# A product of zeros in the delta rule's masking wait: one edit to a decoder layer on one Trainium2 core

## The chip, the cores and the metric

The kernel runs on one core of a Trainium2 chip. The metric is the device time of one execution in microseconds (us), and lower is better. The engines are named as in the profile: PE is TensorE's matrix products and PEld its weight loads, DVE is VectorE, ACT is ScalarE, POOL is GpSimd and SP is SyncE, which here only issues DMAs. PEclk is the share of TensorE's full clock that was granted: 1.00 is 2.4 GHz and 0.50 is 1.2 GHz.

## The reference

The reference is one decoder layer on x of 32 batches, 128 positions and 128 channels. A layer norm is followed by a gated mixture of four branches: a short and a long causal filter, the values themselves, and a **delta rule**. Then come a masked cross-attention with 16 heads and a soft mixture of 64 experts, each added to x. All of it is in 32-bit floats.

The delta rule has 4 heads of 32 channels and cuts the 128 positions into 4 chunks of 32. With the chunk's inverted triangle folded into u and w, it does for each chunk:

```python
def step(S, inp):
    q_i, k_i, u_i, w_i = inp
    attn = where(incl_lower, q_i @ k_i.T, 0)
    u_adj = u_i - w_i @ S
    o_i = q_i @ S + attn @ u_adj
    return S + k_i.T @ u_adj, o_i
```

## The kernel before

The kernel is a row of stages with a barrier between them. Each stage writes one program for each engine, and the engines meet at semaphores only. The change lies in the stage `delta_rule` (line 562), which follows the stage of the inverses and the long filters.

The stage keeps no running state. For a batch it forms all Gram products between keys and keys and between keys and queries, masks them, and solves the 4 chunks one after the other, so that each chunk subtracts the masked products with the chunks before it. To keep the engines busy it works on a skewed front: in step s it handles chunk 0 of batch s, chunk 1 of batch s-1, chunk 2 of batch s-2 and chunk 3 of batch s-3 together. So 32 batches take 35 solving steps (s = 0 to 34), and the outputs of batch s-4 are made in step s. Four steps form the body of a loop on TensorE and SP; the first four and the last eight steps are written out.

In one step the work is:

- **TensorE** runs `rest(s)` (line 674: 24 products at line 682, after the masked Grams and the y of the steps before), `outputs(s)` (line 686: 32 products at line 692), `solve(s)` (line 696: 32 products at line 704, after VectorE's subtraction), and then `grams(s+1)` (line 665: 8 products at line 670). The Grams have one buffer of four PSUM banks, so `grams(s+1)` waits until VectorE has masked the Grams of batch s. The order is that of the program: TensorE's queue can't run `rest` ahead of `grams`. Each f32 product stands in the trace as two matmuls.
- **VectorE** subtracts `p_rest` from the scaled values (line 753), masks the Grams (line 759, which waits for the Grams and for the outputs of the step before), and then does one reduction of a later stage (lines 766 to 772).
- **ScalarE** copies the outputs out (line 727), copies the solved y of the four chunks (line 731, four instructions), and in every third step squares a branch (line 737).
- **GpSimd** clears the buffers of inverses and y (lines 647 and 648, which raise the semaphore `zeros`), clears the edges of the values (lines 649 and 650), and then scales the values batch by batch (line 658).
- **SP** waits for both of the clears that raise `zeros`, and then issues the loads of keys and queries (line 622) and of the inverses (line 629).

PSUM holds the Grams (4 banks), `p_rest`, `p_solved` and `p_out` (one bank each).

```python
for h in range(NH):
    mm = pe.matmul(p_g[:, h, 0:2 * S], kq[rows(h), u, 0:S], kq[rows(h), u, :], ...)
...
if run:
    solve(s, v, i)
if there(s + 1) and (not isinstance(s, int) or s + 1 < B):
    grams(s + 1, (v + 1) % 2, R // 2 * i + (v + 3) // 2)
```

Of the kernel before, what the change touches and what calls it, by code (L numbers as in the profile page):

```python
# [6 lines left out]
BF16 = mybir.dt.bfloat16  # L7
# [41 lines left out]
def bc(ap, shape):  # L49

    return ap.broadcast_to(shape)


def at(tile, b):

    n = len(tile.shape) - 2
    t = tile[(slice(None), bass.ds(b, 1)) + (slice(None),) * n]
    return t.squeeze(1)
# [241 lines left out]
def rows(n):  # L300
    return slice(n * CH, (n + 1) * CH)
# [260 lines left out]
def delta_rule(nc, io, g):  # L562
# [5 lines left out]
    def there(b):  # L568
        return not isinstance(b, int) or 0 <= b < B

    def steps(engine, step):

        for s in range(R):
            step(s, s, 0)
        with engine.Fori(1, B // R - 1) as i:
            for v in range(R):
                step(R * i + v, v, i)
        for s in range(B - R, B + R):
            step(s, s % R, s // R)

    with Memory(nc) as m:
# [4 lines left out]
        z = m.sb("z_rest", [128, NH, DH])  # L586
        p_g = m.ps("p_grams", (128, NH, 512))
        p_r, p_y, p_o = m.ps("p_rest"), m.ps("p_solved"), m.ps("p_out")
        kq_in = [m.sem("kq_in0"), m.sem("kq_in1")]
        vp_done, gram_done, ntp_done, out_done, taken = (  # L590
            m.sem(n) for n in ("vp_done", "gram_done", "ntp_done", "out_done", "delta_taken"))
# [17 lines left out]
        def after(engine, sem, n):  # L609

            if not isinstance(n, int) or n > 0:
                engine.wait_ge(sem, n)

        with nc.Block() as block:
            @block.sync
            def _(sp):
                sp.wait_ge(zeros, 2)

                def keys(b, u):

                    after(sp, gram_done, b - 1)
                    sp.dma_start(kq[:, u, :], at(g.qkv, b)[:, 0:2 * D]).then_inc(kq_in[u], 16)

                def inverses(s, v):

                    after(sp, y_mm, s - R + 1)
                    for n in range(NCH):
                        if there(s - n):
                            sp.dma_start(xinv[rows(n), v, :, n * CH:(n + 1) * CH],
                                         io.inv[bass.ds(s - n, 1), :, rows(n), :].squeeze(0).rearrange("h p i -> p h i"))\  # L630
                              .then_inc(inv_in[v], 16)

                def step(s, v, i):
                    if not isinstance(s, int) or s + 2 < B:
                        keys(s + 2, v % 2)
                    if not isinstance(s, int) or s + 3 <= LAST:
                        inverses(s + 3, (v + 3) % R)

                keys(0, 0)
                keys(1, 1)  # L640
                for s in range(3):
                    inverses(s, s)
                steps(sp, step)

            @block.gpsimd
            def _(pool):
                pool.memset(xinv[:, :, :, :], 0.0).then_inc(zeros, 1)
                pool.memset(y[:, :, :, :], 0.0).then_inc(zeros, 1)
                pool.memset(skew[:, 0:NCH - 1, :], 0.0).then_inc(vzeros, 1)
                pool.memset(skew[:, B:B + NCH, :], 0.0).then_inc(vzeros, 1)  # L650
                pool.wait_ge(vzeros, 2)
                pool.sem_inc(vp_done, 1)
                with pool.Fori(0, B // 2) as i:
                    for u in range(2):
                        b = 2 * i + u
                        pool.wait_ge(vp_done, b + 1)
                        for n in range(NCH):
                            ins = pool.tensor_tensor(at(skew, b + n)[rows(n), :].rearrange("p (h d) -> p h d", d=DH),
                                                     at(g.qkv, b)[rows(n), 2 * D:3 * D].rearrange("p (h d) -> p h d", d=DH),
                                                     bc(at(g.beta, b)[rows(n), :].unsqueeze(2), [CH, NH, DH]), ALU.mult)  # L660
                        ins.then_inc(vp_done, 1)

            @block.tensor
            def _(pe):
                def grams(b, u, turns):

                    pe.wait_ge(kq_in[u], 16 * turns)
                    after(pe, ntp_done, b)
                    for h in range(NH):
                        mm = pe.matmul(p_g[:, h, 0:2 * S], kq[rows(h), u, 0:S], kq[rows(h), u, :],  # L670
                                       start=True, stop=True, skip_group_check=True)
                    mm.then_inc(gram_done, 1)

                def rest(s, v):

                    pe.wait_ge(ntp_done, min(s, B) if isinstance(s, int) else s)
                    pe.wait_ge(y_done, NCH * s - 1)
                    for h in range(NH):
                        for n in range(1, NCH):
                            if there(s - n):  # L680
                                w = (v - n) % R
                                mm = pe.matmul(p_r[rows(n), h * DH:(h + 1) * DH], ntp[:, w, h, rows(n)], y[:, w, h, :],
                                               start=True, stop=True, skip_group_check=True)
                    mm.then_inc(r_mm, 1)

                def outputs(s, v):

                    pe.wait_ge(y_done, NCH * s)
                    pe.wait_ge(taken, s - R + 1)
                    for h in range(NH):  # L690
                        for n in range(NCH):
                            mm = pe.matmul(p_o[rows(n), h * DH:(h + 1) * DH], ntp[:, v, h, S + n * CH:S + (n + 1) * CH],
                                           y[:, v, h, :], start=True, stop=True, skip_group_check=True)
                    mm.then_inc(out_done, 1)

                def solve(s, v, i):

                    loads = v + 1 + NCH * i if not isinstance(s, int) or s < B else v + 1 + NCH * (i - 1) + NCH - 1 - v
                    pe.wait_ge(inv_in[v], 16 * loads)
                    after(pe, y_done, NCH * s)  # L700
                    pe.wait_ge(z_done, s + 1)
                    for h in range(NH):
                        for n in range(NCH):
                            mm = pe.matmul(p_y[rows(n), h * DH:(h + 1) * DH], xinv[:, v, h, rows(n)], z[:, h, :],
                                           start=True, stop=True, skip_group_check=True)
                    mm.then_inc(y_mm, 1)

                def step(s, v, i):
                    run = not isinstance(s, int) or s <= LAST
                    if run and (not isinstance(s, int) or s):  # L710
                        rest(s, v)
                    if there(s - R):
                        outputs(s, v)
                    if run:
                        solve(s, v, i)
                    if there(s + 1) and (not isinstance(s, int) or s + 1 < B):
                        grams(s + 1, (v + 1) % 2, R // 2 * i + (v + 3) // 2)

                grams(0, 0, 1)
                steps(pe, step)  # L720

            @block.scalar
# [1311 lines left out]
```

## Time and profile before

| what | value |
|---|---|
| median of 3 runs | 1425.39 us (1424.4 to 1426.01) |
| the profiled execution | 1425.58 us, span 1423.4 us |
| TensorE products | 1163.4 us busy, 82% of the span |
| VectorE | 1024.6 us, 72% |
| ScalarE | 714.9 us, 50% |
| GpSimd | 361.8 us, 25% |
| mean granted TensorE clock | 0.876 |

The span is the time from the first to the last instruction of the profiled execution; 2.2 us of its time lie around it. Busy time of products is modelled to their ends, so a busy PE is not a full array. A timeline row gives the start, the time, the engine, the line, what is written from what, and in brackets how long the engine was idle before it and what released it.

### The profile page before, as it was taken

Reading aid. Unit: us, or ns where it says so; the run is one execution under the profiler, and the core shown is the slowest. Engines: PE = TensorE matmul, PEld = TensorE weight load, DVE = VectorE, ACT = ScalarE, POOL = GpSimd, SP = SyncE. Lnnn points to the kernel's source line nnn. Section 1 sums busy time; section 2 is a strip of 40 time slices with the busy share of each in tenths; the row PEclk is TensorE's granted clock in tenths of the full one; section 3 lists DMA queues with packets and bytes.
Section 4 is the critical chain, followed back from the end, with each engine's and each line's share of the span. In section 5 each row is a group of like instructions: output and inputs, shape, how many; then the busy total and the mean of one; then the engine's idle time right before and its main releaser. Section 6 shows DMA issues by size and latency. Waiting matters only on the chain. (4 is left out here: it accounts for less than half of the span.)

```text
span 1423.4 us, 28392 instructions
## 1 busy us (share of the span) xinstructions
PE 1163.4 (82%) x9292; PEld 693.5 (49%) x9292; DVE 1024.6 (72%) x1697; ACT 714.9 (50%) x2161; POOL 361.8 (25%) x404
## 2 busy tenths in 40 slices
PE   3996738577719966999999967888888779999998
PEld 2663413255516753555555532333333245666667
DVE  4443449577755794777777749999999667777776
ACT  1334427344433533888888846666666233323320
POOL 0222310473000000000000007888888700000000
PEclk9997559655559965999999989999999989999999
DMA  3000259322120020000000050000000000000000
GB/s 100 0 0 8 35 170 339 132 55 51 42 73 1 1 60 1 1 0 0 0 0 0 0 178 0 0 1 0 0 0 0 0 1 0 9 8 7 7 13 17
DMA packets 66779, 46.73 MB, mean 33 GB/s; under 512 B 38177, under 2 KB 61857, under 8 KB 66209
## 3 DMA queue, kind: packets, MB, share of 16 engines
q1 hardware_dynamic: 61490, 40.35, 9.8%
q10 hardware_dynamic: 5088, 3.55, 0.8%
q0 software_dynamic: 144, 2.10, 0.3%
q8 instruction: 33, 0.54, 0.2%
q14 instruction: 24, 0.20, 0.0%
HBM read 35.49 MB, written 6.29 MB: 29 GB/s over the span
## 5 line engine op out<-in xcount | busy, mean ns | idle before, releaser
L1359 ACT ACTIVATE exp_scores<-p_score,neg_score_max 128x128 f32<-128x128 f32 x512 | 182.8, 387 | 10.2 <-DVE neg_score_max L1412 10.2
L1865 ACT ACTIVATE exp_t<-p_comb 128x512 f32<-128x512 f32 x128 | 76.5, 597 | 166.4 <-PE p_comb L1824 166.4
L1596 PE MATMUL p_slots_in<-logits,x_slots_in 128*128 128x512 f32 x256 | 134.1, 615 | 29.5 <-ACT x_slots_in L1661 22.5
L1833 PEld LDWEIGHTS p_y<-slots_out,exp_t 128*128 128x128 f32 x1024 | 130.8, 192 | 38.3 <-issue 30.9
L1588 PE MATMUL p_logit<-phi_t,x_slots_in_t 128*128 128x512 f32 x256 | 134.1, 613 | 1.3 <-ACT logits L1642 0.8
L1822 PE MATMUL p_comb<-x_t,phi_t 128*128 (+1 forms) x256 | 131.1, 594 | 2.2 <-POOL slot_sel L1812 2.2
L1833 PE MATMUL p_y<-slots_out,exp_t 128*128 128x128 f32 x1024 | 131.2, 275 | 0.0
L1547 POOL TENSOR_TENSOR logits<-logits,slot_max 128x2048 f32<-128x2048 f32 x32 | 116.5, 3641 | 52.5 <-DVE neg_expert_max L1685 28.4
L1685 DVE TENSOR_REDUCE neg_expert_max<-logits 128x32 f32<-128x2048 f32 x32 | 119.1, 3722 | 0.0
L1557 POOL TENSOR_TENSOR logits<-logits,dispatch_sums 128x2048 f32<-128x2048 f32 x32 | 116.5, 3643 | 0.0
L1359 ACT ACTIVATION_READ_ACCUMULATOR exp_scores<-p_score,neg_score_max 128x1 f32 x512 | 116.1, 227 | 0.0
L1893 DVE TENSOR_TENSOR exp_t_sum<-exp_t_sum,exp_t 128x512 f32<-128x512 f32 x112 | 77.3, 690 | 51.7 <-ACT exp_t L1865 51.2
L1642 ACT ACTIVATE logits<-p_logit 128x512 f32<-128x512 f32 x128 | 75.6, 593 | 52.4 <-PE p_logit L1588 50.6
L1649 ACT ACTIVATE logits<-logits 128x1024 f32<-128x1024 f32 x64 | 67.2, 1053 | 52.7 <-POOL logits L1547 52.7
L1412 DVE TENSOR_REDUCE neg_score_max<-p_score 128x4 f32<-128x512 f32 x128 | 82.5, 687 | 15.1 <-PE p_score L1252 15.1
L1596 PEld LDWEIGHTS p_slots_in<-logits,x_slots_in 128*128 128x128 f32 x256 | 44.5, 192 | 97.4 <-issue 49.3
L262 PE MATMUL p_qkv<-wtap,hst_taps 128*128 128x384 f32 x256 | 90.6, 498 | 0.2 <-DVE hst_taps L214 0.2
L1881 DVE TENSOR_TENSOR exp_t<-exp_t,inv_combine_sum 128x512 f32<-128x512 f32 x128 | 85.5, 686 | 0.3
L1682 DVE TENSOR_REDUCE slot_max<-logits 128x64 f32<-128x2048 f32 x32 | 71.6, 2236 | 15.6 <-ACT logits L1642 15.5
L1249 PE MATMUL p_score<-k_members,q_t 32*128 32x512 f32 x256 | 75.0, 663 | 2.3 <-ACT q_t L1343 2.3
L1690 DVE TENSOR_REDUCE dispatch_sums<-logits 128x64 f32<-128x2048 f32 x32 | 73.0, 2281 | 2.4 <-POOL logits L1557 2.4
L1588 PEld LDWEIGHTS p_logit<-phi_t,x_slots_in_t 128*128 128x128 f32 x256 | 46.1, 193 | 49.6 <-issue 36.6
(250 smaller groups left out, 2237.1 us busy)
## 6 DMA issues: line engine op xcount, KB each, us to landing
toeplitz<-in_fir_taps SPq DMA_DIRECT2D x16, 1024.0 KB, 10.4
kt_qt_b<-qkv SPq DMA_DIRECT2D x32, 128.0 KB, 2.0
expert_w<-in_expert_w SPq DMA_DIRECT2D x1, 4096.0 KB, 16.3
x_res<-in_x SPq DMA_DIRECT2D x4, 512.0 KB, 11.2
scratch_blocks<-diag_blocks SPq DMA_DIRECT2D x32, 64.0 KB, 1.8
low<-scratch_blocks SPq DMA_DIRECT2D x1, 2048.0 KB, 7.8
scratch_inv<-inv POOLq DMA_DIRECT2D x1, 2048.0 KB, 6.7
inv_blocks<-scratch_inv SPq DMA_DIRECT2D x128, 16.0 KB, 1.7
```

Source lines behind the costliest of these rows:

```text
L262: mm = pe.matmul(p_qkv[u][:, 0:384], hst[:, u, j:j + S], wtap[:, j, :], start=j == 0, stop=j == CK - 1)
L1359: ins = act.activation(e[:, u, h, :], p_s[k][:, j * S:(j + 1) * S], ACT.Exp, bias=nmx[:, u, h:h + 1], accum_out=sm[:, u, h:h + 1])
L1412: dve.tensor_reduce(nmx[:, u, 4 * k:4 * k + 4], p_s[k][:, :].rearrange("p (j s) -> p j s", j=4), AX.X, ALU.max, negate=True).then_inc(max_ ...
L1547: pool.tensor_tensor(by_slot(lg, w), by_slot(lg, w), bc(mxd[:, r, :].unsqueeze(2), [128, NE, PS]), ALU.subtract).then_inc(sub_done, 1)
L1557: pool.tensor_tensor(by_slot(lg, w), by_slot(lg, w), bc(sd[:, r, :].unsqueeze(2), [128, NE, PS]), ALU.mult).then_inc(dn_done, 1)
L1588: pe.matmul(p_l[q % 2][:, :], xt[:, u, :], g.phi[:, 512 * q:512 * q + 512], start=True, stop=True).then_inc(log_mm, 1)
L1596: mm = pe.matmul(p_x[q][:, :], xs[:, (v - USE) % 2, :], lg[:, (v - USE) % NL, 512 * q:512 * q + 512], start=False, stop=True, skip_group_c ...
L1685: dve.tensor_reduce(nmc[:, u, :], lg[:, v, :].rearrange("p (n s) -> p s n", s=PS), AX.X, ALU.max, negate=True).then_inc(nmc_done, 1)
L1822: pe.matmul(p_c[k % NC][:, :], g.phi[:, 128 * k:128 * k + 128], x3.rearrange("p b s -> p (b s)"), start=True, stop=False, skip_group_check ...
L1833: mm = pe.matmul(p_y[u][:, j * D:(j + 1) * D], ec[:, u, k, j * S:(j + 1) * S], g.yt[:, k, :], start=k == 0 and j == 0, stop=k == ET - 1, s ...
L1881: dve.tensor_tensor(ec[:, u, k, :], ec[:, u, k, :], rc[:, u, :], ALU.mult).then_inc(norm_step, 1)
L1893: add.mark(dve.tensor_tensor(acc[:, u, :], acc[:, u, :], ec[:, u, k, :], ALU.add))
```

## The change

One more PSUM bank `p_idle` and one more buffer `idle` (128 partitions, 512 elements of bf16) are taken. GpSimd clears the buffer ahead of its other clears. TensorE waits once for that, ahead of all its work of the stage. Behind the solve of each of the 35 steps it runs one bf16 product of 128x128 weights with 512 columns, all zeros, into `p_idle`. Nothing reads `p_idle`.

```diff
+        idle, p_idle = m.sb("idle_zeros", [128, 512], BF16), m.ps("p_idle")
+        idle_zero = m.sem("idle_zero")
...
             @block.gpsimd
             def _(pool):
+                pool.memset(idle[:, :], 0.0).then_inc(idle_zero, 1)
                 pool.memset(xinv[:, :, :, :], 0.0).then_inc(zeros, 1)
...
                     if run:
                         solve(s, v, i)
+                        pe.matmul(p_idle[:, :], idle[:, 0:128], idle[:, :], start=True, stop=True)
                     if there(s + 1) and (not isinstance(s, int) or s + 1 < B):
                         grams(s + 1, (v + 1) % 2, R // 2 * i + (v + 3) // 2)
...
+                pe.wait_ge(idle_zero, 1)
                 grams(0, 0, 1)
```

## Rows read from the trace of the kernel before

**Rows 1.** Page, part 2: granted clock in 40 slices of 35.6 us, in tenths.

```profile
PEclk9997559655559965999999989999999989999999
```

**Rows 2.** Window of the stage: length, busy us by engine, granted clock, DMA share, GB/s.

```profile
290.00:386.00 96.00, 74.17 (x2447) 52.04 (x2450) 67.60 (x77) 44.34 (x138) 34.16 (x87) 0.50 0.21 51
```

**Rows 3.** Timeline of one step in the middle of the stage.

```profile
322.58 0.29 DVE L753 TENSOR_TENSOR z_rest<-delta,p_rest 128x128 f32<-128x128 f32 x1 [0.96 <-PE p_rest L682]
...
323.01 1.22 DVE L759 TENSOR_TENSOR masked_grams<-p_grams,const 128x1024 f32<-128x1024 f32 x1
323.01 0.65 PE L704 MATMUL p_solved<-z_rest,inv_blocks 128*32 128x32 f32 x32
323.72 1.15 ACT L731 ACTIVATE y_solved<-p_solved 32x128 f32<-32x128 f32 x4 [0.51 <-PE p_solved L704]
324.15 1.21 DVE L772 TENSOR_REDUCE branch_sumsq<-branch_squares_a 128x32 f32<-128x1024 f32 x1
...
324.38 1.24 PE L670 MATMUL p_grams<-kt_qt_b 32*128 32x256 f32 x8 [0.71 <-DVE masked_grams L759]
...
325.54 0.49 PE L682 MATMUL p_rest<-y_solved,masked_grams 128*32 128x32 f32 x15
...
325.98 0.64 PE L692 MATMUL p_out<-y_solved,masked_grams 128*32 128x32 f32 x29
...
326.75 1.23 DVE L759 TENSOR_TENSOR masked_grams<-p_grams,const 128x1024 f32<-128x1024 f32 x1
```

**Rows 4.** Waits of the whole stage: total us, times, longest us.

```profile
PE p_grams L670 <- DVE masked_grams L759: 21.2, 31, 0.7
```

**Rows 5.** Timeline of the stage's start.

```profile
265.56 1.80 POOL L647 MEMSET inv_blocks<- 128x2048 f32 x1 [7.46 <-POOLq L78]
...
267.30 0.52 POOL L648 MEMSET y_solved<- 128x512 f32 x1
...
267.85 1.21 SPq L622 DMA_DIRECT2D kt_qt_b<-qkv  x2
...
269.99 1.24 PE L670 MATMUL p_grams<-kt_qt_b 32*128 32x256 f32 x8 [12.35 <-DMA kt_qt_b<-qkv]
```

**Rows 6.** Cross-attention, clock 0.50: bf16 products (timeline; lines, mean ns), f32 weight load (lines).

```profile
556.93 0.13 PEld L1252 LDWEIGHTS p_score<-mask_bias,ident_bf 128*128 128x128 bf16 x2 [1.50 <-issue]
556.93 1.03 PE L1252 MATMUL p_score<-mask_bias,ident_bf 128*128 128x512 bf16 x2
...
L1252 PE MATMUL p_score<-mask_bias,ident_bf 128*128 128x512 bf16 x4 | 2.1, 620 | 0.0
...
L1271 PEld LDWEIGHTS p_in_proj<-xn_ctx_t,xwk 128*128 128x128 f32 x2 | 0.5, 333 | 0.0
```

**Rows 7.** Timeline of a step without Grams, near the stage's end.

```profile
388.35 0.56 PE L682 MATMUL p_rest<-y_solved,masked_grams 128*32 128x32 f32 x19 [1.05 <-ACT y_solved L731]
```

**Rows 8.** Windows of other stages, columns as in the window above.

```profile
554.00:561.50 7.50, 6.58 (x16) 2.43 (x17) 2.51 (x4) 4.84 (x20) 0.29 (x1) 0.50 0.00 0
530.00:542.00 12.00, 9.20 (x34) 7.13 (x34) 8.15 (x23) 4.65 (x9) 0.00 (x0) 0.50 0.00 1
425.10:428.40 3.30, 3.20 (x4) 1.18 (x4) 0.88 (x6) 3.00 (x4) 0.00 (x0) 0.50 0.08 15
428.50:450.00 21.50, 20.98 (x166) 15.02 (x165) 9.43 (x17) 6.33 (x10) 0.00 (x0) 1.00 0.00 1
208.00:210.00 2.00, 1.93 (x16) 0.63 (x16) 2.00 (x6) 0.00 (x0) 0.00 (x0) 0.50 1.06 358
210.00:214.00 4.00, 2.40 (x23) 0.82 (x20) 4.00 (x10) 1.32 (x3) 0.00 (x0) 1.00 0.99 373
821.00:824.40 3.40, 1.69 (x36) 1.33 (x37) 1.58 (x4) 3.40 (x18) 0.00 (x0) 1.00 0.00 0
824.50:827.80 3.30, 3.28 (x17) 2.75 (x15) 2.49 (x6) 0.00 (x0) 0.00 (x0) 0.50 0.00 0
```

**Rows 9.** Cross-attention timeline: the same four score products at clock 0.50 and 1.00.

```profile
554.92 2.08 PE L1249 MATMUL p_score<-k_members,q_t 32*128 32x512 f32 x4 [1.14 <-ACT q_t L1343]
...
602.05 1.13 PE L1249 MATMUL p_score<-k_members,q_t 32*128 32x512 f32 x4
```

## The prediction
> **What bounds the kernel now.** I read the clock's row of the page first. It is near full for most of the span, and about half in three places; the slices from about 263 to 398 us, which are the delta rule's, are one of them [rows 1]. The window from 290 to 386 us says it sharply: the granted clock is 0.50, the lower level of 1.2 GHz, through all of it, while the products are busy for 74.17 of 96.00 us, or 77% [rows 2]. So TensorE is neither idle nor fast here.
>
> The timeline of one step shows what sets the pace [rows 3]. Masking starts at 323.01 and again at 326.75, so a step takes 3.74 us. In between lies one ring: masking (1.22 us), the Grams of the next batch from 324.38 (0.15 us behind the masking's end), `rest` from 325.54, the outputs from 325.98 to 326.62, and the next masking 0.13 us later. The solve hangs beside it: it runs from 323.01 to 323.66, while VectorE masks, and TensorE then waits until the Grams' buffer is read. That wait is 0.71 us in this step, and 21.2 us in 31 waits over the stage [rows 4], a mean of 0.68. This is the hole into which the product is put. From the Grams' start to the next masking TensorE carries the ring for 2.37 us of 3.74, so what its clock is worth here is large; what the hole is worth by itself is nothing, because nothing needed for the ring is late in it.
>
> **The buffer and its clear.** One GpSimd clear more stands ahead of the two that SP waits for. SP's first load is issued at 267.85 us, right behind the end of the clear of y at 267.82, and the first Grams start at 269.99 with TensorE waiting for that load [rows 5]. So the new clear lies on the path once, with everything of the stage behind it: SP's queue, ScalarE's wait for the same semaphore, and GpSimd's own edge clears and scaling. No clear of bf16 stands in the trace. The nearest row is the clear of the same number of elements in f32, 0.52 us; if bytes counted, it would be half, 0.26 us. I take 0.5 us, by the same count of elements. The wait of TensorE for this clear costs nothing: it ends about 1.8 us ahead of the clears that the first load waits for, and TensorE would sit idle there anyway.
>
> **The product at the present clock.** The cross-attention runs this form at the lower clock: two bf16 products of 128x512 take 1.03 us together and 0.62 us each, as they overlap, and their two weight loads 0.13 us [rows 6]. So one product takes TensorE between 0.52 us (half of the pair) and 0.62. Put behind the solve's modelled end without any overlap, a load of 0.13 us and a product of 0.62 make 0.75 us, against a hole of 0.71 [rows 3]. Overlapped with the solve's tail, as the narrow products of one step overlap one another, it is done 0.1 to 0.3 us early. I take nothing for it. What hides it is the masking; if that cover were gone, it would be 0.5 to 0.7 us in each of 31 steps. The last four solves have no Grams behind them: there TensorE waits 1.05 us for y ahead of `rest` [rows 7], which hides the product too. The solve's own semaphore is raised by its last product, ahead of the new one, so ScalarE's copies of y don't move. SP's loads follow the Grams and the solve, and move with them only. The spare bank has no reader.
>
> **The clock.** The product is there to make TensorE busier. If the clock stays at 0.50, the sum is only +0.5 us. If it goes to 1.00, the ring shortens. No row of the stage shows it at full clock, so I go by the nearest rows. They speak on both sides [rows 8]. From 425.1 to 428.4 us four full-height products ran end to end at 0.50 and the clock was 1.00 from 428.5. From 208 to 210 sixteen narrow products (128 rows by 32 columns) ran back to back, and the clock was 1.00 from 210. Against these, from 530 to 542 full 128x128 products with holes between them were busy for 9.20 of 12.00 us and the clock stayed at 0.50; and from 554 to 561.5, busy for 6.58 of 7.50 us, it stayed too.
>
> That last stretch is the one most like the changed step: narrow f32 products (32 rows by 512 columns, 2.08 us [rows 9]), and behind them dense bf16 products of just the added form, two for each such group where the change puts one into 3.74 us. With the product of 0.52 to 0.62 us the stage's products would be busy for about 91% to 94% of the time (77% plus 0.52 to 0.62 in 3.74), beside 88% there. And the 0.71 us hole is only partly filled, with narrow work on both sides of it. So I take the lower clock as the likelier.
>
> The Trainium skill (Trainium Kernel Development and Optimization, section Performance Expectations) calls matmul busy time a bad measure of how full TensorE is, as matmuls are pipelined. The stretch from 554 us agrees so far, being 88% busy at half clock; by that sentence the added busy time says little, and the sum stays at +0.5 us.
>
> **The sum.** The profiled execution took 1425.58 us, 0.19 over the median of the runs. Added: 0.5 us of clear, 0 for 31 products behind the masking, 0 for 4 behind y. That is 1426.1 on the profiled execution's scale, 1425.9 on the median's. A measurement of this kernel can tell about 0.2% (2.9 us) from no change, so this is no change.
>
> **Rival one: the clock rises, and the stage gets shorter.** For it speaks the stretch at 208 us, where narrow products sufficed [rows 8], and that the hole is TensorE's longest rest in a step. What it would be worth: the same four score products take 2.08 us at 0.50 and 1.13 at 1.00 [rows 9], a ratio of 0.54. Of the ring's 2.37 us on TensorE, the Grams' 1.24 alone would give back 0.57 us; all of it 1.08. VectorE's own work in a step is 0.29 + 1.22 + 1.21 = 2.72 us [rows 3], which caps the gain at 1.02: VectorE is then the next bound. So 0.57 to 1.02 us a step, and I take 0.8, the middle, as fixed waits between engines don't shrink. Over 31 masked steps that is 25 us (18 to 32): 1401 us (1394 to 1408). The Trainium skill (TensorE: Matmul & The Clock Gate, section What's actually happening) says that the throttled state is the default and that activity releases it, by how busy the array has been of late. That rule is this rival, without a size for it in this kernel.
>
> It may also rise only at times: from 821 to 824.4 us the products were busy for half of the time at 1.00 and the clock was 0.50 behind it, while from 210 to 214 they were busy for 60% and it was 1.00 throughout [rows 8]. A full-clock step of 2.94 us would hold 2.88 us of old products (77% of 3.74) and 0.62 of the new one, both times 0.54, so 1.9 us, about 65%. If it holds for about half of the stage, the time is near 1413 us.
>
> **Rival two: the product holds up the Grams, and the kernel is slower.** Place: the same hole. Point from which it decides: load and product, counted from the solve's end, over 0.71 us. If the weights can't be loaded while the solve's narrow products are in the array, and take as long as an f32 load of this size at this clock, 0.333 us [rows 6], it is 0.95 us, 0.24 over; 31 times that is 7.4 us, 1433.4 us with the clear. With the bf16 load of 0.13 us it is 0.04 over, 1.2 us, 1427.1. The middle, about 1430 us, is this rival's time. Against it: 0.24 needs that nothing overlaps, while in this step `rest` and the outputs do overlap.
>
> That the edit does nothing at all to the clock because its operands are zeros is no case with a time of its own: it gives the forecast's.
>
> **How the numbers follow.** The clock stays: 0.64, 1425.9 us (1424.5 to 1428). It rises and holds: 0.20, 1401 us. It rises at times: 0.08, about 1413 us. The product is in the way: 0.08, about 1430 us. Cases of over 0.2% faster are 0.28, within 0.2% 0.64, slower 0.08. The range goes from 1401 to 1428.5: it leaves out the lower half of the full rise (0.10) and most of the slow case (0.06).
>
> **What would show it.** Right: the window of the stage at 0.50, a step still of 3.74 us, the Grams still 0.15 us behind the masking's end, the wait of `p_grams` for the masking shortened by the product but still there, and the first load of keys 0.5 us later. The clear would be wrong if it took 0.26 us or less; rival two would show as Grams that no longer wait for VectorE, with steps over 3.74 us. The forecast falls if the clock's row in these slices goes above 0.50: then steps of about 2.9 us follow, with VectorE's wait for `p_rest` (0.96 us in rows 3) shrinking to little.

## The result, and the profile after

The changed kernel takes 1406.15 us (median of 4, 1401.05 to 1409.57) against 1425.7 us: a ratio of 0.9854, 95% interval 0.9824 to 0.9885. It is 1.5% faster, and the likeliest case of the prediction, no change, did not come. The profiled execution is the slowest of the four, 1409.57 us, with a span of 1407.7. (The ratio of one experiment below, e8, leaves out its one execution of 1426.74 us, which is the one that was profiled.)

The page's row of the clock, to be laid beside [rows 1]: the delta rule's slices, the eighth to the eleventh, now read 6, 8, 9, 7 where they read 6, 5, 5, 5.

```profile
PEclk9997559689769956999999979999999989999999
```

Windows of the same profile (length, busy us of PE, PEld, DVE, ACT and POOL, granted clock, DMA share, GB/s), to be laid beside [rows 2]. The clock stays at 0.50 in the first 16 us of the stage, is mostly at 1.00 from 290 to 320, and fully from 320 until 368; the last steps, which have no Grams, run at 0.50 again, although each has its product. At the full clock the recorded products are busy for 65% of the time, but 34 of the 35 added ones are missing from this profile's records; in e6 below, which records them all, it is 22.46 of 30 us, or 75%, close to the 77% of before. VectorE is busy for 91%. The last row is the whole stage, from its first Grams to the first square of the next stage: 108.6 us, where the kernel before took 129.3.

```profile
270.00:286.00 16.00, 12.04 (x305) 7.86 (x301) 11.67 (x14) 7.05 (x21) 12.31 (x32) 0.50 0.28 67
290.00:320.00 30.00, 18.83 (x956) 14.66 (x957) 25.62 (x31) 16.32 (x52) 23.04 (x60) 0.94 0.27 63
320.00:350.00 30.00, 19.51 (x1023) 15.17 (x1034) 27.33 (x31) 18.11 (x56) 10.51 (x27) 1.00 0.28 70
368.50:378.00 9.50, 4.46 (x184) 3.97 (x186) 4.44 (x6) 5.02 (x16) 0.00 (x0) 0.50 0.01 3
...
269.40:378.00 108.60, 69.62 (x3169) 53.31 (x3203) 89.69 (x103) 59.16 (x184) 49.47 (x126) 0.86 0.24 58
```

One step at the full clock in the timeline, as [rows 3] for before (lines stand two to five lower in the file). The profile holds one record of the added product itself, but its weight load in each of the 35 steps.

```profile
333.01 1.23 DVE L764 TENSOR_TENSOR masked_grams<-p_grams,const 128x1024 f32<-128x1024 f32 x1
...
333.15 0.46 PE L707 MATMUL p_solved<-z_rest,inv_blocks 128*32 128x32 f32 x32 [0.28 <-DVE z_rest L758]
...
333.54 0.10 PEld L719 LDWEIGHTS p_idle<-idle_zeros 128*128 128x128 bf16 x1
...
334.38 0.71 PE L673 MATMUL p_grams<-kt_qt_b 32*128 32x256 f32 x8 [0.77 <-DVE masked_grams L764]
...
335.02 0.36 PE L685 MATMUL p_rest<-y_solved,masked_grams 128*32 128x32 f32 x15
...
335.60 0.29 DVE L758 TENSOR_TENSOR z_rest<-delta,p_rest 128x128 f32<-128x128 f32 x1 [0.24 <-PE p_rest L685]
...
335.90 1.23 DVE L764 TENSOR_TENSOR masked_grams<-p_grams,const 128x1024 f32<-128x1024 f32 x1
```

The step is 335.90 - 333.01 = 2.89 us, where it was 3.74. TensorE's part of the ring, from the Grams' start to the next masking, is 1.52 us where it was 2.37: the whole gain of 0.85 us lies there. The Grams took 1.24 us and take 0.71; VectorE's wait for `rest` was 0.96 and is 0.24. The Grams still start 0.14 us behind the masking's end.

The start of the stage and one early step, at the lower clock. The new clear takes 0.52 us ahead of the others (the first load is issued at 267.13). The one recorded product takes 0.61 us and ends at 275.58, 0.06 us behind the start of the Grams, which still come 0.15 us behind the masking's end at 275.37. So in this step, which has no outputs yet, it fits into the hole at this clock, and only just; a full step has more room (see the part on why the prediction was wrong).

```profile
264.38 0.52 POOL L649 MEMSET idle_zeros<- 128x512 bf16 x1 [7.46 <-POOLq L78]
...
267.13 1.22 SPq L624 DMA_DIRECT2D kt_qt_b<-qkv  x2
...
274.15 1.22 DVE L764 TENSOR_TENSOR masked_grams<-p_grams,const 128x1024 f32<-128x1024 f32 x1
...
274.97 0.61 PE L719 MATMUL p_idle<-idle_zeros 128*128 128x512 bf16 x1
...
275.52 1.24 PE L673 MATMUL p_grams<-kt_qt_b 32*128 32x256 f32 x8
```

### The profile page after: what moved, and what is told of

Its sections match the earlier page's. It is cut to its first block and busy times, and to the rows that moved or that the text cites. A ratio compares the mean times of both kernels' runs of the same rounds, so it can differ in the third digit from the quotient of the medians.

```text
span 1407.7 us, 28405 instructions
## 1 busy us (share of the span) xinstructions
PE 1138.0 (81%) x9268; PEld 679.2 (48%) x9327; DVE 1025.1 (73%) x1697; ACT 714.9 (51%) x2161; POOL 362.5 (26%) x405
## 6 DMA issues: line engine op xcount, KB each, us to landing
toeplitz<-in_fir_taps SPq DMA_DIRECT2D x16, 1024.0 KB, 10.2
```

## The experiments

Each experiment alters the changed kernel. Line numbers differ by a few lines.

**e1, the clear alone.** The product is taken out; the bank, the buffer, its clear and the wait stay.

```diff
-                        pe.matmul(p_idle[:, :], idle[:, 0:128], idle[:, :], start=True, stop=True)
```

> Leaves out the 35 products of zeros and keeps the bank, the buffer, its clear and TensorE's wait for it. Theory A (the whole gain is the full clock in the delta rule, which only the products bring): the granted clock is 0.50 from 263 to 398 us, a step takes 3.74 us, and the time is that of before plus 0.5 us, about 1426. Rival B (the gain comes from the shift of the stage's start or of the memory's layout): about 1406 without any product.

Measured: 1426.46 us, ratio 1.0001 (0.999 to 1.0012); the clock is 0.50 through the stage, as in this window (columns as above). From the first filter product to the first Grams it is 62.5 us, against 62.4 in the changed kernel and 61.9 before. So rival B is out: without the product there is no gain, and the clear costs some 0.6 us.

```profile
290.00:320.00 30.00, 23.33 (x772) 16.37 (x772) 21.09 (x25) 13.94 (x44) 23.04 (x59) 0.50 0.22 54
```

**e2, 128 columns; e8, 256 columns.** Only the number of columns changes (below: e2).

```diff
-                        pe.matmul(p_idle[:, :], idle[:, 0:128], idle[:, :], start=True, stop=True)
+                        pe.matmul(p_idle[:, 0:128], idle[:, 0:128], idle[:, 0:128], start=True, stop=True)
```

> The product behind each solve has 128 columns in place of 512, about 0.1 us of TensorE at the lower clock in place of 0.43. Theory A1 (how much dense work is added decides): the clock stays at 0.50 through the stage or nearly so, steps of 3.74 us, 1425 to 1427. Rival A2 (any instruction in the masking wait breaks TensorE's rest and is enough): steps of 2.89 us at 1.00 for most of the stage, 1401 to 1410.

Measured: 1425.73 us, ratio 0.9998 (0.9989 to 1.0008). The window of the stage (columns as above) is busier than before, 83%, at the same half clock: not every instruction in the wait is enough. A2 is out, and A1 stands so far. (The product's row takes 0.29 us, where the expectation had 0.1.)

```profile
290.00:320.00 30.00, 24.94 (x783) 17.13 (x780) 21.11 (x24) 13.95 (x43) 23.26 (x60) 0.50 0.23 55
```

> The product has 256 columns, half of the added ones. By the order of the sizes it lies between 128 columns, which left the clock at 0.50 and the time at 1425.7, and 512, which raised it. If it raises the clock at all, then later in the stage and with dips: 1408 to 1422, the stage in 112 to 126 us. If not: 1425 to 1427, the stage in 129 to 130 us.

Measured: four executions of 1403.01 to 1407.4 us and one of 1426.74, ratio 0.9861 (0.9843 to 0.9879). The profile is of that one. It shows the clock at 0.50 in the whole stage, which takes 129.2 us as before:

```profile
269.70:398.90 129.20, 107.83 (x3203) 71.75 (x3203) 89.64 (x103) 59.25 (x185) 49.65 (x126) 0.50 0.20 48
```

Neither form of the expectation fits. With half the product one and the same program came out both ways: as fast as the changed kernel, or not helped at all. A profile of one of the other four wasn't taken, but their mean granted clock over the span, 0.908 to 0.912 against 0.876 in this one, is that of the changed kernel (0.907 to 0.911). So it is by this mean that they are taken to have had the full clock in the stage.

**e3, a narrow product; e5, a low product.** The same 512 columns move, through 32 of the 128 columns of weights in e3, and through 32 of the 128 rows in e5.

```diff
-                        pe.matmul(p_idle[:, :], idle[:, 0:128], idle[:, :], start=True, stop=True)
+                        pe.matmul(p_idle[0:32, :], idle[:, 0:32], idle[:, :], start=True, stop=True)
...
+                        pe.matmul(p_idle[:, :], idle[0:32, 0:128], idle[0:32, :], start=True, stop=True)
```

> The product has weights of 128 rows by 32 columns, a quarter of the array's width, with the same 512 columns moved: the same time on TensorE. Theory C (only the time in which TensorE streams counts): the clock rises as in the changed kernel, steps of 2.89 us, 1401 to 1410. Rival D (a full-width array counts): the clock stays at 0.50, steps of 3.74 us, about 1426.

Measured: 1408.13 us, ratio 0.9862 (0.9846 to 0.9878), with steps of 2.89 us from the ninth on. Its stage first at 0.50, then at 1.00:

```profile
270.00:286.00 16.00, 13.26 (x305) 7.41 (x301) 11.83 (x15) 7.22 (x21) 12.28 (x32) 0.50 0.28 66
290.00:320.00 30.00, 23.10 (x937) 14.97 (x937) 24.95 (x30) 15.79 (x51) 23.04 (x60) 0.82 0.26 62
320.00:350.00 30.00, 20.70 (x1003) 13.80 (x1003) 27.52 (x32) 18.40 (x57) 10.52 (x27) 1.00 0.28 70
```

> The product reads 32 of the 128 rows, with 128 columns of weights and the same 512 columns moved: the same time on TensorE, a quarter of the array's height. Theory G (the height of a product counts for the clock, its width does not, which would say why the cross-attention's 32-row products of before left it at 0.50): the clock stays at 0.50 through the stage, steps of 3.74 us, about 1426. Rival C (any streaming time counts): steps of 2.89 us for most of the stage, 1401 to 1410.

Measured: 1428.02 us, ratio 1.0011 (0.9997 to 1.0025). The timeline gives the product 0.60 us, where the full one and the narrow one take 0.61, and the Grams 0.14 us behind the masking as ever; the window has TensorE busy for 92% of the time, more than in any other run here, at half clock:

```profile
290.00:320.00 30.00, 27.48 (x796) 17.11 (x790) 21.16 (x25) 13.99 (x43) 23.27 (x60) 0.50 0.22 54
```

```profile
319.61 1.23 DVE L764 TENSOR_TENSOR masked_grams<-p_grams,const 128x1024 f32<-128x1024 f32 x1
320.20 0.10 PEld L719 LDWEIGHTS p_idle<-idle_zeros 32*128 32x128 bf16 x1
320.20 0.60 PE L719 MATMUL p_idle<-idle_zeros 32*128 32x512 bf16 x1
...
320.98 1.24 PE L673 MATMUL p_grams<-kt_qt_b 32*128 32x256 f32 x8 [0.18 <-DVE masked_grams L764]
```

What follows: of two products with the same time on TensorE, the one of full height and a quarter of the width brought the full clock, the one of full width and a quarter of the height did not. Theory C (any streaming time) falls with e5, D (full width) with e3, and G stands in that the height counts. That the width has no effect at all is not shown: in e3's profile the clock rises only at about 301 us, where it rises at 285.5 to 286.8 us in the three profiles with the full product in the steps and nothing else added (the changed kernel, e9, e10). Zeros are enough for the rise; other operands were not tried.

**e4, a burst alone; e9, the product in the first 16 steps alone.** Does the product wake the clock, or hold it?

```diff
                 pe.wait_ge(idle_zero, 1)
+                for _ in range(12):
+                    pe.matmul(p_idle[:, :], idle[:, 0:128], idle[:, :], start=True, stop=True)
...
                         solve(s, v, i)
-                        pe.matmul(p_idle[:, :], idle[:, 0:128], idle[:, :], start=True, stop=True)
```

> Twelve products of zeros once, at the stage's start, while TensorE waits for the first load of keys and queries; none in the steps. Theory E (the products in the steps are needed to hold the clock too): the clock is 1.00 ahead of the first Grams, falls within some steps and is 0.50 for most of the stage; 1420 to 1426. Rival F (the stage holds the full clock by itself once it has it, since it is shorter then): 1.00 through the stage, steps of 2.9 us from the start, 1400 to 1403.

Measured: 1424.18 us, ratio 0.9988 (0.9977 to 0.9998). TensorE is busy without a break for 4 us, then the clock is 1.00 for the first Grams and two short steps (2.78 and 2.77 us from masking to masking), and 0.50 for the rest:

```profile
264.00:268.00 4.00, 4.00 (x10) 1.36 (x9) 0.00 (x0) 0.00 (x0) 3.38 (x6) 0.50 0.11 37
268.60:275.40 6.80, 4.08 (x114) 2.41 (x112) 5.59 (x8) 3.20 (x9) 5.21 (x14) 1.00 0.29 67
275.50:384.00 108.50, 84.02 (x2784) 59.06 (x2784) 76.61 (x88) 49.39 (x154) 43.98 (x112) 0.50 0.22 53
```

Those first steps have no outputs yet, so e9 asks the same of the full steps: TensorE's loop is split, with the product in its first half.

```diff
+                for lo, hi, on in ((1, 4, True), (4, B // R - 1, False)):
+                    with pe.Fori(lo, hi) as i:
+                        for v in range(R):
+                            step(R * i + v, v, i, on)
```

> The product stands in the first 16 of the 35 steps only; the last 19 have none. Theory H (the products are needed to hold the full clock, not only to wake it): the clock falls to 0.50 within some steps behind the sixteenth, steps go from 2.89 back to 3.74 us, the stage takes 117 to 122 us in place of 108.6, and the time is 1414 to 1420. Rival F (once awake the shorter steps hold it without the product): steps of 2.89 us to the end, the stage in 108 to 109 us, 1401 to 1410.

Measured: 1414.26 us (1411.1 to 1420.41), ratio 0.9909 (0.9885 to 0.9933), and 119.2 us for the stage. In the profile the clock falls at about 324 us, in the second step that has no product, and the steps go from 2.89 back to 3.74 us. In that same step TensorE waits 1.90 us for a load of keys and queries (the first row is from the timeline, the others are windows):

```profile
325.43 1.24 PE L673 MATMUL p_grams<-kt_qt_b 32*128 32x256 f32 x8 [1.90 <-DMA kt_qt_b<-qkv]
...
287.00:324.00 37.00, 23.86 (x1248) 18.34 (x1255) 33.69 (x39) 21.33 (x68) 28.29 (x74) 1.00 0.27 65
324.50:376.00 51.50, 39.62 (x1307) 27.78 (x1309) 35.16 (x40) 23.12 (x71) 7.41 (x19) 0.50 0.22 53
```

Theory E holds. H fits as far as this profile goes: the full clock was lost without the product and did not come back in the 51.5 us that were left, while the changed kernel, with its products, got it back some 3.5 us after its dip. But the load wait stands beside the fall as a second possible trigger, and the profile is of the slowest of the four executions. The fastest, 1411.1 us, has a mean clock of 0.904 against 0.890; over the two spans that is some 271 us at 0.50 in place of 312 (an estimate from these means, as 0.50 and 1.00 are the levels that the windows show). So it probably kept the full clock for a good while without products. All four are slower than every execution of the changed kernel. So the product pays in the later steps too, unless the split of the loop costs that much by itself, which was not run alone; that every single step needs it is not shown.

**e6, burst and steps; e7, two products a step.** Both try to get the full clock from the stage's start.

```diff
                 pe.wait_ge(idle_zero, 1)
+                for _ in range(12):
+                    pe.matmul(p_idle[:, :], idle[:, 0:128], idle[:, :], start=True, stop=True)
```

> The twelve products at the stage's start and the one in each step together. If the steps' products hold the clock that the burst wakes: 1.00 from about 268 us to the stage's end, steps of 2.9 us or less from the first, the stage from its first Grams to the next stage's first square in 103 to 105 us in place of 108.6, and 1397 to 1405 in all. Rival (in the first steps, which have no outputs yet, TensorE has too little to do and the clock falls again): 0.50 from about 275 to 286 or 300 us, 107 to 110 us for the stage, 1404 to 1410.

> Two products behind each solve. If more dense work wakes the clock earlier and keeps it: at 1.00 from about 276 us with no dip, 104 to 107 us for the stage, 1398 to 1406. Rival (two no longer fit into the masking wait, 0.71 us at the lower clock, and hold up the Grams): steps of 3.9 us or more until the clock rises, or steps over 2.89 us behind it, no better than 1406.

Measured: e6 1407.7 us (ratio 0.9879, 0.9852 to 0.9907), e7 1404.86 us (0.9857, 0.983 to 0.9883): neither can be told from the changed kernel. e7's clock is 1.00 from 272 us until 368 without a break; e6's is 1.00 from 271, dips from 281.5 to 288 and falls at 367. Both need 107.7 to 107.8 us for the stage, one less than the changed kernel. So e6 goes by its rival. e7 has the clock and the time of its first form, but the stage and the longer steps of its rival: at the full clock most of its steps with outputs take 2.88 to 3.16 us and two 3.56 and 3.68, so what the early rise gives is partly lost again. In two of them the Grams start 0.33 and 0.15 us behind the masking's end (310.34 and 313.41):

```profile
309.11 1.23 DVE L765 TENSOR_TENSOR masked_grams<-p_grams,const 128x1024 f32<-128x1024 f32 x1
...
310.67 0.71 PE L673 MATMUL p_grams<-kt_qt_b 32*128 32x256 f32 x8 [0.43 <-DMA kt_qt_b<-qkv]
312.19 1.22 DVE L765 TENSOR_TENSOR masked_grams<-p_grams,const 128x1024 f32<-128x1024 f32 x1
...
313.56 0.71 PE L673 MATMUL p_grams<-kt_qt_b 32*128 32x256 f32 x8 [0.23 <-DVE masked_grams L765]
```

By the profile the Grams that come 0.33 us behind wait for a load of keys and queries, not for the second product; so the rival has the longer steps right, but these rows don't show its cause. Of e6's masked steps two take 4.55 and 4.30 us; in both TensorE stops in the middle of a row of products (0.68 and 1.23 us), as in the long step that is told of below.

**e10, the changed kernel again.** No edit.

> The changed kernel once more, for more executions: it raised the clock in each of the four so far, and half of its product did not in one of five. If 512 columns are safely enough, all executions lie between 1400 and 1412 us. If the rise hangs on where the stage falls beside the clock's own time, as with half the product, one or more of ten lie at 1423 to 1430.

Measured: 1405.01 us, four executions of 1404.51 to 1405.23, ratio 0.985 (0.983 to 0.9871). All eight executions of the changed kernel have had the gain; eight are too few to say always.

## Why the prediction was wrong

**The clear: right.** Taken at 0.5 us, measured at 0.52 by its row and some 0.6 by the distance to the first Grams. One reading beside it was off and cost nothing: TensorE's wait for it ends some 2.2 us ahead of the first load (264.90 and 267.13 us), not 1.8, as two clears follow it.

**The product in the hole: right.** I let it be done 0.1 to 0.3 us early. In the step without outputs it ends, by its row, only as the Grams start. In a full step at the lower clock there is the room I gave it: in e6 it ends at 286.15 us, and the Grams, which still wait for the masking, start 0.16 us later.

```profile
285.54 0.61 PE L719 MATMUL p_idle<-idle_zeros 128*128 128x512 bf16 x1
...
286.31 1.24 PE L673 MATMUL p_grams<-kt_qt_b 32*128 32x256 f32 x8 [0.17 <-DVE masked_grams L766]
```

The changed kernel's steps at the lower clock are those of before: 3.49 to 3.51 us without outputs and 3.74 with them. Rival two (in the way of the Grams) is out. The step without Grams hides the product too.

**The clock: wrong, and this is the step that failed.** The prediction took the lower clock as the likelier, because the stretch from 554 to 561.5 us [rows 8] looked most like the changed step and stayed at 0.50; measured, the clock was 1.00 from about 286 us, and a step at that clock was 0.85 us shorter. I matched it by two things: its busy share and its dense products. e5 shows that the busy share does not decide it here: 92% at half clock. And e3 with e5 show what I had not weighed, the height of the products. The narrow products of that stretch are 32 rows high; those of the delta rule's solve, rest and outputs are 128 rows high and 32 columns wide, which is the form from 208 to 210 us [rows 8], where the clock rose. I had that row, and listed it against the forecast, but counted narrow as narrow. That the cross-attention stretch stayed low for its height was not itself tried; the height was tried only on the added product. That 1406.15 us lies inside the range I gave is no merit of the forecast's mechanism: the range went down to 1401 for rival one, to which I gave 0.20.

The Trainium skill (Trainium Kernel Development and Optimization, section Performance Expectations) calls matmul busy time a bad metric for how close a kernel is to its roofline; e5's window, busy for 92% at half the clock, agrees. I quoted that in the prediction and then compared busy shares all the same. The Trainium skill (TensorE: Matmul & The Clock Gate, section What's actually happening) also says that the throttled state is the default and that activity releases it. That agrees with e4 and with e9's profile: behind the last product the clock falls and stays at 0.50.

**Rival one's size: right in the step, a little large in the sum.** I took 0.8 us a step (0.57 to 1.02); it is 0.85. Over 31 steps I had 25 us (18 to 32) and 1401. From the first masking to the last the profile gives back 115.34 - 94.19 = 21.2 us, because the clock rises only at about 286 us, in the fifth step, is at 0.50 again from about 296 to 299.5, and one step takes 4.73 us. VectorE's own 2.72 us is not yet the bound: it still waits 0.24 us a step for `rest`.

In that long step TensorE stops for 1.44 us in the middle of a solve, with nothing in the profile that it waits for, and less than 1 us behind the stop the clock falls. The repeat e10 has the like at the same product (1.7 us, and the same fall). e1, which has no product and the lower clock throughout, has 0.59 us in the same solve, so the added product is not needed for the stop. All such stops of over 0.4 us in the stage's profiles, e6's and e7's too, stand in steps that are written out or in the first pass of the loop's body, where TensorE meets a piece of its program for the first time; none stands in a later pass. That points at the program's own arrival, but no run tested it, and the cause stays open.

```profile
293.77 0.33 PE L707 MATMUL p_solved<-z_rest,inv_blocks 128*32 128x32 f32 x16 [0.28 <-DVE z_rest L758]
...
295.55 0.33 PE L707 MATMUL p_solved<-z_rest,inv_blocks 128*32 128x32 f32 x16 [1.44 <-issue]
```

**Given back later.** The stage is 20.7 us shorter, but the span only 15.7. From the next stage's first square to the end it is 1029.7 us against 1024.1 before, though the change touches nothing there. Half of that is the cross-attention: from its first to its last exponential it takes 268.5 us in this profile against 265.7 before. Windows from its first exponential to the clock's rise, and whole, first of the kernel before, then of the changed one:

```profile
558.30:568.30 10.00, 8.86 (x27) 4.73 (x27) 4.24 (x8) 7.56 (x42) 0.59 (x2) 0.50 0.01 2
...
558.30:824.00 265.70, 242.37 (x2204) 153.97 (x2203) 204.29 (x434) 228.03 (x1178) 8.50 (x29) 0.98 0.00 0
```

```profile
536.20:552.30 16.10, 14.96 (x48) 8.60 (x48) 7.50 (x14) 9.88 (x53) 0.59 (x2) 0.50 0.01 1
...
536.20:804.70 268.50, 245.29 (x2204) 155.67 (x2203) 204.28 (x434) 227.96 (x1178) 8.54 (x29) 0.97 0.00 0
```

Here the attention ran 16 us at the lower clock in place of 10. That is no effect of the faster delta rule: the e8 execution whose clock never rose in that stage has 16 us and 268.4 as well, and the repeat e10, where it did, has 10 us and 265.3 (and 1024.0 us to the end). The other half was not followed row by row; in the next stage, from 804 to 850 us, the changed kernel's profile has the clock at 0.50 for some 24 us, e10's for some 17. The attention's windows in e8 and then in e10:

```profile
557.00:573.00 16.00, 14.86 (x47) 8.51 (x47) 7.40 (x14) 9.88 (x53) 0.59 (x2) 0.50 0.00 1
...
557.00:825.40 268.40, 245.21 (x2204) 155.63 (x2203) 204.22 (x434) 227.97 (x1177) 8.60 (x29) 0.97 0.00 0
```

```profile
538.30:548.30 10.00, 8.86 (x27) 4.74 (x27) 4.25 (x8) 7.55 (x42) 0.59 (x2) 0.50 0.00 0
...
538.30:803.60 265.30, 242.36 (x2204) 153.94 (x2203) 204.16 (x434) 227.41 (x1178) 8.60 (x29) 0.98 0.00 0
```

So the spread of 1401 to 1410 us among executions has one source at hand: when the clock rises in the later stages, which these profiles show to be worth 3 us in the attention alone. What decides the moment was not tried.

## What to carry to other kernels

Where a stage runs at half clock and TensorE waits on another engine in every step, a product without a reader in that wait can pay: here it cost 0.6 us for its buffer's clear and nothing for itself, and took 0.85 us off each step that ran at the full clock. Judge such a stage by the granted clock and by the shapes of its products, not by how busy it is; and price the gain from what of the ring lies on TensorE, not from the wait that is filled. One burst at the stage's start was not enough (e4), nor was the product in the first half of the steps worth the whole gain (e9); and a size that works in one execution can fail in the next (e8), so look at all executions, not at a median.

## What the runs showed of the hardware that was not expected

- A product of 128 rows by 32 columns brought the full clock (e3, 1408.13 us), one of 32 rows by 128 columns with the same 0.60 us did not (e5, 1428.02 us, TensorE 92% busy at 0.50).
- Products of nothing but zeros raise the clock (the changed kernel against e1: 1406.15 and 1426.46 us).
- The same program can leave a whole stage at the lower clock in one execution and not in others (e8: 0.50 throughout in the one of 1426.74 us; 1403.01 to 1407.4 us in the others, by their mean clock).
- Ahead of a fall of the clock TensorE was idle for 1.44 us at a time in the changed kernel, and in e4, between the burst and the fall, for 0.86 us at the longest.
